# Layer-1 attention as one pipeline of 64 steps, with scores in both orientations; fp32 down projection in the layer-0 experts

### What does this kernel compute?

```python
# layer 0, feed-forward: 32 experts, each with a buffer of 320 token slots
h = jax.nn.silu(jnp.einsum('ecd,edh->ech', buf, wg)) * jnp.einsum('ecd,edh->ech', buf, wu)
out_e = jnp.einsum('ech,ehd->ecd', h, wd)
gathered = out_e[flat_e, jnp.minimum(pos, capacity - 1)]
contrib = gathered * (flat_g * keep.astype(xf.dtype))[:, None]
routed = jnp.zeros_like(xf).at[tok].add(contrib)
...
# layer 1, attention: query is the layer norm of x, key and value are the context
q = (query @ Wq.T + bq).reshape(b, tq, NUM_HEADS, HEAD_DIM).transpose(0, 2, 1, 3)
...
scores = jnp.einsum('bhqd,bhkd->bhqk', q, k) / np.sqrt(HEAD_DIM)
attn = jax.nn.softmax(scores, axis=-1)
attn = jnp.nan_to_num(attn, nan=0.0)
out = jnp.einsum('bhqk,bhkd->bhqd', attn, v)
out = out.transpose(0, 2, 1, 3).reshape(b, tq, EMBED_DIM)
return out @ Wo.T + bo
```

### Which lines change?

In the layer-0 experts the down projection takes the unsplit fp32 hidden block and weights, one fp32 matmul where there were three fp32r passes, one step earlier; the three casts on ScalarE, the split on GpSimd and the one on VectorE go away. The combine stage goes away as well: the weight splits, the combine of the later sequences, the norms, queries and output projections are placed at fixed steps of one unrolled attention pipeline of 64 steps. In a step TensorE makes the scores twice. The first set has the queries on the partitions, and VectorE takes only its row maximum. The second has the keys on the partitions, and a matmul of the broadcast maximum against minus the identity subtracts the maximum in PSUM; ScalarE's exp reads that and writes what the values product loads as weights. The transposes, the subtraction on VectorE and the copy behind the transposes go away. Queries and output projection are single fp32 matmuls instead of three passes; ScalarE instead of VectorE copies the values product out of PSUM.

```diff
-        @block.gpsimd
-        def _(g):
-            with g.Fori(0, E0 // 2) as i:
-                for q in range(2):
-                    for n in range(2):
-                        blocks.pool_lo(g, i * 4 + (2 * q + n), 2 * q + n, P, CAP)
...
-            def dn_high(x):
-                if x:
-                    e, half, q = x
-                    act.wait_ge(blocks.h_free, e * 2 + 2)
-                    act.wait_ge(raw_dn[q], half * 16 + 16)
-                    act.activation(e_.dnh[q][:], e_.raw_dn[q][:], ACT.Copy).then_inc(s.dn_hi, 1)
...
-                    blocks.scalar_hi(act, x[0] * 2, 2 * x[2], P, CAP)
-                if x:
-                    blocks.scalar_hi(act, x[0] * 2 + 1, 2 * x[2] + 1, P, CAP)
-                dn_high(x)
...
-                    pe.wait_ge(s.dn_lo, e + 1)
+                    pe.wait_ge(raw_dn[q], half * 16 + 16)
                     pe.wait_ge(s.sum_copied, e + 1)
                     for n in range(2):
-                        w = slice(n * P, (n + 1) * P)
-                        pe.wait_ge(blocks.lo, e * 2 + n + 1)
-                        three_pass(pe, pSum[:, 0:CAP], e_.dnh[q][:, w], e_.dnl[q][:, w],
-                                   e_.hh[2 * q + n][:], e_.hl[2 * q + n][:], start=n == 0, stop=n == 1)\
-                            .then_inc(blocks.h_free, 1)
+                        pe.wait_ge(blocks.h_ready, e * 2 + n + 1)
+                        pe.matmul(pSum[:, 0:CAP], e_.raw_dn[q][:, n * P:(n + 1) * P], e_.h[2 * q + n][:],
+                                  start=n == 0, stop=n == 1).then_inc(blocks.h_free, 1)
 
...
-                turn_back(expert(i, r - 3))
-                down(expert(i, r - 2))
+                turn_back(expert(i, r - 2))
+                down(expert(i, r - 1))
...
-def layer0_combine(nc, k, d):
...
+    jobs = [(d.w3[e], k.w3h[:, e * W3C:(e + 1) * W3C], k.w3l[:, e * W3C:(e + 1) * W3C]) for e in range(E3 + 1)]
+    jobs += [(d.gates, k.gth[:], k.gtl[:]), (d.sel, k.selh[:], None)]
+    sync_w, scalar_w, vector_w = load_and_split(nc, k, "m_w", jobs)
...
+    STEPS = CHUNKS * GROUPS
+    TURN, VALUE = 2, 4
...
+    S, ST = (k.ps[0], k.ps[1]), (k.ps[2], k.ps[3])
+    QUAD = (k.ps[6], k.ps[4])
+    pT, pO = k.ps[4], k.ps[6]
+    pv = [ps[:, 0:HEADS * KD] for ps in (k.ps[5], k.ps[7])]
+    COMBINE = (2, 3, 4, 6)
...
+    def steps(first, step, side, last):
+        first()
+        for u in range(STEPS + VALUE):
+            step(u)
+            side(u // GROUPS, u % GROUPS)
+        last()
...
+            def step(u):
+                if u < STEPS:
+                    v.wait_ge(s.scores, u + 1)
+                    v.reduce_max(k.mx[:, u % 4, :], S[u % 2][:].rearrange("p (h t) -> p h t", t=P), axis=AX.X).then_inc(s.max, 1)
+                if u % 4 == 1 and u >= 9:
+                    normalize(u // 4 - 2)
+                if u % 4 == 0 and 8 <= u < 8 + 4 * len(jobs):
+                    vector_w(v, u // 4 - 2, u // 4 - 1)
+            def side(c, u):
+                if c < CHUNKS - 1:
+                    if u in COMBINE:
+                        k.combine.vector(v, (c + 1) * T + COMBINE.index(u))
+                    if u == 7:
+                        norm.vector(v, c + 1, rows_of(c + 1))
+                    if 11 <= u < 15:
+                        q3(c + 1, u - 11)
+                if 1 <= c < CHUNKS:
+                    if u == 7:
+                        clear(c)
+                    if u == 8:
+                        add_out(c - 1)
+                    if u == 10:
+                        add_bias(c - 1)
...
-                        v.reduce_max(k.mx4[:, u % 2, :], heads, axis=AX.X)
-                        v.drain()
-                        if u >= 2:
-                            v.wait_ge(s.turned, it * GROUPS + u - 1)
-                        v.tensor_tensor(k.e[u % 2][:].rearrange("p (h t) -> p h t", t=P), heads,
-                                        k.mx4[:, u % 2, :].unsqueeze(2).to_broadcast([P, 4, P]), ALU.subtract)\
-                            .then_inc(s.centred, 1)
...
+            def step(u):
+                e = u - TURN
+                if 0 <= e < STEPS:
+                    act.wait_ge(s.turned, e + 1)
+                    act.activation(k.e[e % 2][:], ST[e % 2][:], ACT.Exp, scale=float(HD) ** -0.5).then_inc(s.exp, 1)
+                if u % 4 == 0 and u >= 8:
+                    take_pv(u // 4 - 2)
+                if u % 4 == 2 and 6 <= u < 6 + 4 * len(jobs):
+                    scalar_w(act, (u - 6) // 4, (u - 6) // 4 + 1)
+
+            def side(c, u):
+                if c < CHUNKS - 1:
+                    if u == 8:
+                        apply_norm(c + 1)
+                    if u == 9:
+                        take_x(c + 1)
+                    if 10 <= u < 14:
+                        query(c + 1, u - 10)
+                if 1 <= c < CHUNKS and u == 6:
+                    take_o(c - 1)
...
-                    last = pe.matmul(S[u % 2][:, tile[q]], k.q3[q][r, tile[j]], k.k3m[j % 2][r, tile[q]],
+                for n in range(4):
+                    last = pe.matmul(S[u % 2][:, tile[n]], k.q3[c % 2][n][r, tile[j]], k.k3m[q % KV][r, tile[n]],
                                      start=True, stop=True)
...
-            def turned(it, u):
-                pe.wait_ge(s.exp, it * GROUPS + u + 1)
-                for q in range(4):
-                    last = pe.transpose(k.ps[4][:, tile[q]], k.e[u % 2][:, tile[q]], k.ident)
+            def turned(u):
+                q, g = divmod(u, 4)
+                c, j = divmod(q, T)
+                if u >= 2:
+                    pe.wait_ge(s.exp, u - 1)
+                pe.wait_ge(s.max, u + 1)
+                r = slice(32 * g, 32 * g + 3 * HD)
+                for n in range(4):
+                    out = ST[u % 2][:, tile[n]]
+                    pe.matmul(out, k.k3m[q % KV][r, tile[n]], k.q3[c % 2][n][r, tile[j]], start=True, stop=False)
+                    last = pe.matmul(out, k.mx[:, u % 4, n:n + 1].to_broadcast([P, P]), k.minus_id[:], start=False, stop=True)
                 last.then_inc(s.turned, 1)
 
-            def values(it, u):
-                j, g = divmod(u, 4)
-                pe.wait_ge(s.taken, it * GROUPS + u + 1)
...
+                for n in range(4):
+                    h = 4 * n + g
+                    last = pe.matmul(pv[q % 2][:, h * KD:(h + 1) * KD], k.e[u % 2][:, tile[n]], k.v9[q % KV][:, h, :],
+                                     start=True, stop=True)
...
+                pe.matmul(QUAD[q % 2][:], k.wa1[:, q * P:(q + 1) * P], k.xs[:], start=True, stop=True).then_inc(s.q, 1)
...
+                    last = pe.matmul(pO[:, tile[j]], k.os[:, tile[j]], k.wa1[:, 4 * P:5 * P], start=True, stop=True)
...
+            def step(u):
+                if u < STEPS:
+                    scores(u)
+                if u >= VALUE:
+                    values(u - VALUE)
+                if 0 <= u - TURN < STEPS:
+                    turned(u - TURN)
+
+            def side(c, u):
+                if c < CHUNKS - 1:
+                    if u == 9:
+                        turn_x(c + 1)
+                    if 10 <= u < 14:
+                        query(c + 1, u - 10)
+                if 1 <= c < CHUNKS:
+                    if u == 6:
+                        turn_o(c - 1)
+                    if u == 7:
+                        project(c - 1)
```

More of the change, by code:

```diff
@@ L793, in load_dn @@
                     e, half, q = x
-                    sp.wait_ge(s.dn_free, e + 1)
+                    sp.wait_ge(blocks.h_free, e * 2 + 2)
                     sp.dma_start(e_.raw_dn[q][:], d.w0[e, :, 2 * HID0:3 * HID0]).then_inc(raw_dn[q], 16)
@@ L826, in step @@
                 load_dn(expert(i, r + 2))
-                store(expert(i, r - 3))
+                store(expert(i, r - 2))
             steps(sp, step)
@@ L918, in step @@
                     blocks.scalar_silu(act, x[0] * 2, 0, P, CAP)
-                out(expert(i, r - 3))
-                sum_copy(expert(i, r - 2))
+                out(expert(i, r - 2))
+                sum_copy(expert(i, r - 1))
                 if x:
                     blocks.scalar_silu(act, x[0] * 2 + 1, 1, P, CAP)
-                    blocks.scalar_hi(act, x[0] * 2, 2 * x[2], P, CAP)
                 gu_high(expert(i, r + 2) if not (isinstance(i, int) and r < 0) else None)
-                if x:
-                    blocks.scalar_hi(act, x[0] * 2 + 1, 2 * x[2] + 1, P, CAP)
-                dn_high(x)
             gu_high(expert(0, 0))
@@ L1637, in layer1_attention @@
 def layer1_attention(nc, k, d):
-    names = ("kv_free", "q", "q_all", "q_hi", "q3", "scores", "centred", "exp", "turned", "taken",
-             "pv", "pv_read", "o_ready", "oT", "o_hi", "o_lo", "out", "xT", "x_hi", "x_lo")
+    names = ("weights_loaded", "minus_one", "minus_id", "scores", "max", "turned", "exp", "pv", "pv_read", "normed", "xT", "xs", "q", "q_read",
+             "q3", "oT", "os", "out", "out_read", "down_loaded")
```

(247 more changed lines are left out.)

64 lines of the change are left out of this document (24 added, 40 removed).

### What did one profiled run look like?

How to read it: one execution, slowest core, us unless ns; L and a number is a source line. 1 busy time by engine, 2 the same in 40 slices (tenths; PEclk the granted TensorE clock), 3 DMA queues, 4 the chain that set the end, 5 groups by cost and what they waited for, 6 DMA issues and landing times. The chain is left out here.

```text
span 1410.1 us, 15224 instructions
## 1 busy us (share of the span) xinstructions
PE 1045.4 (74%) x4327; PEld 788.9 (56%) x4327; DVE 759.8 (54%) x1740; ACT 468.1 (33%) x949; POOL 260.6 (18%) x324
## 2 busy tenths in 40 slices
PE   2656309577773297696895968777898989899998
PEld 1545305367672276485774855544565656556665
DVE  2444555267665465443434426565656766675555
ACT  1222102167775322232322322333433234333222
POOL 0122157534445463000000010000000000000000
PEclk8666555589997555555555558898989999999999
DMA  7000025455555421000000000000000000000000
GB/s 251 8 7 0 10 96 182 140 141 151 152 156 155 150 64 43 7 20 20 10 26 2 19 7 1 8 8 8 8 0 1 1 8 9 16 0 8 0 8 8
DMA packets 67178, 67.34 MB, mean 48 GB/s; under 512 B 7931, under 2 KB 51763, under 8 KB 66868
## 3 DMA queue, kind: packets, MB, share of 16 engines
q1 hardware_dynamic: 63028, 58.30, 13.7%
q0 software_dynamic: 4096, 8.40, 2.0%
HBM read 45.48 MB, written 21.18 MB: 47 GB/s over the span
## 5 line engine op out<-in xcount | busy, mean ns | idle before, releaser
L1422 ACT ACTIVATE s<-ps 128x512 f32<-128x512 f32 x180 | 107.3, 596 | 297.1 <-PE ps L144 297.0
L1364 PE MATMUL ps<-h,d 128*128 128x512 f32 x360 | 190.2, 611 | 4.1 <-ACT sum_b L1445 3.5
L1468 DVE TENSOR_TENSOR h<-s,ps 128x512 f32<-128x512 f32 x180 | 122.8, 682 | 112.1 <-ACT s L1422 102.2
L1809 PE MATMUL ps<-v,pt 128*128 128x9 f32 x512 | 120.1, 365 | 14.4 <-ACT pt L1763 14.4
L1809 PEld LDWEIGHTS ps<-v,pt 128*128 128x128 f32 x512 | 113.9, 327 | 24.8 <-ACT pt L1763 19.1
L1473 DVE TENSOR_TENSOR h<-h,ps 128x512 f32<-128x512 f32 (+1 forms) x160 | 109.9, 687 | 18.8 <-PE ps L1345 4.3
L1719 DVE TENSOR_REDUCE mx<-ps 128x4 f32<-128x512 f32 x64 | 44.2, 691 | 93.9 <-PE ps L1791 92.7
L1760 ACT ACTIVATE e<-e 128x512 f32<-128x512 f32 x64 | 40.3, 630 | 140.7 <-DVE e L1723 140.7
L274 POOL TENSOR_TENSOR e_hl<-e_h,e_hh 128x320 fp32r<-128x320 f32 x64 | 68.2, 1067 | 97.6 <-ACT e_hh L270 97.5
L1364 PEld LDWEIGHTS ps<-h,d 128*128 128x128 f32 x360 | 70.1, 196 | 23.9 <-ACT sum_b L1445 4.8
L1345 PE MATMUL ps<-wT,selh 128*128 128x512 f32 x97 | 74.4, 767 | 6.7 <-DVE h L1473 6.2
(11 more groups left out here) (414 smaller groups left out, 2483.8 us busy)
## 6 DMA issues: line engine op xcount, KB each, us to landing
e_rgu<-in_w SPq DMA_DIRECT2D x32, 256.0 KB, 2.7
slot_in<-zero SPq DMA_DIRECT2D x16, 320.0 KB, 4.0
l_keys<-k SPq DMA_DIRECT2D x16, 256.0 KB, 2.5
e_rdn<-in_w SPq DMA_DIRECT2D x32, 128.0 KB, 2.7
k3m<-l_keys SPq DMA_DIRECT2D x16, 256.0 KB, 2.6
e_rows<-slot_in SPq DMA_DIRECT2D x32, 112.0 KB, 2.1
slot_out<-e_out SPq DMA_DIRECT2D x32, 112.0 KB, 2.2
raw_w<-in_w SPq DMA_DIRECT2D x9, 352.0 KB, 3.7
```

The source lines that it names most:

```text
L1364: pe.matmul(out[:], w[0:m, n * P:(n + 1) * P], k.h[p % line.SLOTS_H][0:m, :], start=first, stop=last, skip_group_check=True).then_inc(line ...
L1422: self.eng.activation(k.s[g][0:m, :], k.gu[g][0][0:m, :], ACT.Silu).then_inc(line.silu, 1)
L1468: v.tensor_tensor(hid, k.s[g][0:m, :], k.gu[g][1][0:m, :], ALU.mult).then_inc(line.gu_free, 1)
L1809: last = pe.matmul(k.ps[5][:, c:c + KD], k.pt[:, tile[q]], k.v9[j % 2][:, h, :], start=True, stop=True)
```

### How fast was the old version?

| | before |
|---|---|
| median of 3 runs | 1412.05 us (1409.66 to 1414.34) |
| profiled execution: time, span | 1411.93 us, 1410.1 us |
| busy share of the span | PE 74%, DVE 54%, ACT 33%, POOL 18% |
| last matmul of the layer-0 experts | starts at 438.54 us |
| norm, first transposes, first scores of the attention | 472.43, 476.51, 488.12 us |
| first step of the expert layers behind it (GpSimd) | 835.79 us |
| granted clock (1.00 is 2.4 GHz), 300 to 480 us | 0.89 |
| granted clock, 1000 to 1400 us | 0.97 |
| ScalarE casts of the down operands, one expert | 0.47, 0.45 and 0.40 us |
| GpSimd split of a hidden block (twice an expert) | 1.07 us |

### What happened to the run time?

The kernel now needs 2.8% more time.

The changed kernel took 1449.14 us, the median of four runs (1447.12 to 1453.78), against 1410.86 us before in the same rounds: a ratio of 1.0275 with a 95% interval of 1.0239 to 1.031. The profiled execution took 1453.78 us, its span is 1452.0 us. The prediction had 1342 us.

The account below looks back on a forecast made before the run. The prediction took TensorE at half clock to bound the layer-1 attention. From 1412 us it took 10 (attention), 35 (clock) and 25 (experts), giving 1342 us, range 1215 to 1385.

Parts of the forecast that it names:

- The price of the eight matmuls: Layer-1 attention step: eight matmuls for four transposes, about 2.1 us instead of 1.02; 4.8 us a step, some 60 us more.
- The clock lift: Layer-1 attention: dense fp32 queries should lift TensorE's clock in some stretches of each chunk, gaining another 35 us.
- the rival of a TensorE held at full clock: Attention: doubled real matmuls hold full clock, a step takes about 2.4 us, time near 1215 us; no chance of its own given.
- Pauses: Around and between attention steps: of 152 us of prologue and pauses about 80 stay (prologue 35, queries and projections 30, tail 12).
- Experts: Layer-0 experts: without three casts ScalarE drops below TensorE, saving 0.8 us an expert, 25 us over 32.
- The way to slower: Attention: clock never rises, each step waits a further microsecond or more on VectorE; then 1430 us; slower given 0.09.

### Why was the prediction wrong?

The kernel became slower because TensorE, which sets the pace of the attention, pays about 0.18 us on the mean, at half clock, whenever a matmul over 24 partitions follows one over 128 or the other way round, and the new attention alternates the two. In each of 64 steps it issues four pairs: a 24-row matmul for the transposed scores, then a 128-row matmul that subtracts the maximum. These eight matmuls started 0.40 us apart and took 3.23 us, against 1.02 us for the four transposes they replaced. With the same eight matmuls issued four and four, the block took 2.09 us and the kernel 1379.2 us instead of 1449.1. With every matmul of a step on 128 rows, the pairs started 0.21 us apart, a step at half clock took 4.27 us instead of 6.07, and the kernel 1301.5 us. Neither the weights of the subtraction, the maximum broadcast over 128 columns (dense ones instead: 1450.1 us), nor the accumulation of a pair in the same columns (24 rows in both matmuls: 1327.2 us, with the pairs 0.21 us apart) is the cause.

The price can be counted in two ways. A step of the changed kernel has ten changes of row count. Grouping the eight matmuls takes six away and saves 1.13 us, 0.19 a change; 128 rows throughout take the other four away too and save a further 0.67 us, 0.17 a change.

The Trainium skill, page "TensorEngine Tiling (Array Packing)", section "Key Properties", says that changing the tiling mode drains TensorE. This case's traces agree in that a change of row count has a price, 1.80 us for ten of them; that it is a change of this mode is a reading, which no run shows. The page gives no price.

What is lost can be seen in the weight loads. Among matmuls of equal rows a weight load starts some 0.10 us ahead of its matmul, while the record of the matmul before it still runs; behind a change of row count the load and its matmul start together. The trace of the kernel before has both, at the end of a score block:

```profile
697.48 0.41 PE L1791 MATMUL ps<-k3m,xh 24*128 24x128 f32 x1
697.59 0.33 PEld L1791 LDWEIGHTS ps<-k3m,xl 24*128 24x128 f32 x1
697.69 0.41 PE L1791 MATMUL ps<-k3m,xl 24*128 24x128 f32 x1
698.03 1.78 PEld L1809 LDWEIGHTS ps<-v,pt 128*128 128x128 f32 x8
698.03 1.88 PE L1809 MATMUL ps<-v,pt 128*128 128x9 f32 x8
```

Inside the block the matmuls start 0.21 us apart (697.48, 697.69); the values, with 128 rows, follow after 0.34 (698.03). In the changed kernel every one of the eight matmuls stands behind such a change (the subtraction's load and matmul both start at 604.04 us); with 128 rows throughout the load is ahead again (645.16 and 645.26 us).

*Point by point.*

- *The price of the eight matmuls: the step that failed.* The prediction priced them "by the 1.04 us of the score block", about 2.1 us, and a step at 4.8 us. That block is four matmuls of equal rows, so it prices matmuls that follow their own kind: issued four and four the eight did take 2.09 us, alternated they took 3.23. The step took 6.07 us, so 64 steps cost 146 us more than before (2.28 us each) where the prediction had some 60 (its own terms, 3.79 - 1.02 + 2.08, give 4.85 us a step and 68). That a change has a price stood in the trace of before, in the five rows above, though that edge shows only 0.13 us of it (0.34 less 0.21).
- *The clock lift: the second term that failed.* The prediction counted 35 us, without a working, from the clock, which the dense fp32 queries should raise in some stretches of each chunk. It stayed at 0.50 (1.2 GHz) in every window from 460 to 880 us, although TensorE was busy 40.00 of 40 us in each window from 500 to 860. So the rival of a TensorE held at full clock, with a time near 1215 us, did not come either. The Trainium skill, page "TensorE: Matmul & The Clock Gate", Part 1, says that sustained activity brings the full clock. This trace does not agree. In one run with both sets of scores over 128 rows, and the same queries at the same steps, the clock did rise, five times, each time in or behind fp32 queries or an output projection: it was 1.00 (2.4 GHz) from 492 to 504 us, behind the queries issued at 489.12, and 0.50 again from 508 to 560. A rise did not come with every query. The mean over 460 to 720 us was 0.57; at 0.50 the same work would have taken some 36 us longer, an estimate, and about what had been forecast. So the lift was lost where the scores had 24 rows. Fewer changes of row count alone did not bring it back: with the eight matmuls issued four and four (four changes a step) and with 24 rows in the subtraction too (two changes) the clock stayed at 0.50. Why, and why it fell back with 128 rows, is open.
- *Pauses.* Of the 152 us that were not steps before, from the end of the experts to the end of the attention, the prediction kept about 80: 35 ahead of the first scores, 30 for queries and projections inside the pipeline, 12 behind it. Measured: 44 us from the experts' last matmul (408.55) to the first scores (452.84), as the combine and the norm of the first sequences still stand there; then 419 us to the end of the last values near 872, of which 388 are the steps and 31 the rest; then 7 us to the next stage's first instruction (GpSimd, 878.90). The sum, 82 us, held; its first part was dearer and its last cheaper. The two rows of TensorE:

```profile
452.84 1.13 PE L1794 MATMUL ps<-k3m,q 24*128 24x128 f32 x8 [2.53 <-DVE q L1645]
...
868.82 3.52 PE L1818 MATMUL ps<-v,s 128*128 128x9 f32 x16
```

- *Experts.* Forecast 25 us from a period of 4.95 us; measured 30 us with that part alone (1381.4 us). The direction was right, but the two rows that gave 4.95 were one of the longer periods, which alternate with shorter ones; the mean before was 4.70 (18 periods from 302.99 to 387.57 us), after 3.77. The prediction held ScalarE for the limit. Before, from 300 to 400 us, ScalarE was busy 75.31 of 100 us and TensorE 76.28, so neither was full; after, TensorE was busy 95.47 and ScalarE 68.25. Which of the removed pieces (casts, splits, passes) gave the gain no run separates.
- *The way to slower.* For 1430 us the prediction named a clock that never rises and a further wait of a microsecond or more a step on VectorE. The clock did not rise and the microsecond came, but as work on TensorE; VectorE itself waited 300 us in front of the row maximum. So the figure lies near the measured one for another reason.
- *The sum.* By the two profiles, 1411.9 - 30 (experts) + 146 (steps) - 70 (pauses, 152 to 82) = 1458 us, against 1453.8 in the profiled execution and 1449.1 in the median. Beside the forecast, the steps cost 86 us more and the clock gave 35 less. What the pipeline saved between the chunks was real, but at half clock the dearer step took it back, and regrouping alone (64 steps of 4.94 us, still 74 us more than before) only makes it even: with the pairs regrouped the kernel (1379.2 us, ratio 0.9762, 0.9734 to 0.9789) is no faster than with the experts' change alone (1381.4 us, 0.9779, 0.9746 to 0.9813).

### What carries over to other kernels?

Price a new block of small matmuls from rows whose neighbours have the same shapes, and look at the edges of blocks: the distance between starts where the row count changes holds a price of its own. Where matmuls of a few partitions and of all 128 must both be made, issue each kind together. A removed wait helps only as far as the engine that sets the pace has idle time; here TensorE had none in the steady state, so more work on it was paid for in full. A gain expected from the clock depends on what else TensorE does in the same stretch: the same queries went with a rise in one kernel and with none in the other.

### What did the runs show of the hardware that was not expected?

- A change between 24 and 128 rows cost about 0.18 us at half clock: 0.40 us from start to start in place of 0.21, the same whether the weights were dense or broadcast. Behind a change the weight load did not start ahead of its matmul.
- Two blocks of 24 rows on different head groups overlapped: with 24 rows in the subtraction, the scores of the next step started at 601.69 us, at the same time as a matmul of the block before, and a step took 3.77 us, less than its blocks one after the other. The Trainium skill, page "TensorE: Matmul & The Clock Gate", Part 3, describes such concurrency for different row groups. This trace agrees.
- TensorE was busy without a pause for 360 us, from 500 to 860, at a granted clock of 0.50; with the scores over 128 rows it reached 1.00 for up to 12 us at a time (492 to 504).
